# First convolution of a four-layer chain: four chunks of the second image loaded right behind the first image

### What does this kernel compute?

```python
# x: (16, 32, 256, 256) f32; each layer is x + f(groupnorm(x))
def _gn(v, G=16, eps=1e-5):
    g = v.reshape(B_, G, C_ // G, H_, W_)
    m = jnp.mean(g, axis=(2, 3, 4), keepdims=True)
    s = jnp.var(g, axis=(2, 3, 4), keepdims=True)
    return ((g - m) / jnp.sqrt(s + eps)).reshape(v.shape)

x = x + _L0_conv_ref(_gn(x), L0_conv_weight)      # 3x3 conv, weights +-1, divided by DIV  <- the change is here
x = x + _L1_conv_ref(_gn(x), weights1, weights2)  # 16x16 modes of a 2D FFT
x = x + _L2_conv_ref(_gn(x), w1, b1, w2, b2)      # depthwise 3x3 conv with predicted taps
x = x + _L3_conv_ref(_gn(x), W2, b2, W1, b1)      # skewed row LSTM over 256 + 255 steps
```

### What was edited?

Four of image 1's eight chunks are issued directly behind image 0's eight, with no wait. The other four are issued at the steps `h` = 0 to 3 of image 0, in place of chunks 0 to 3; at `h` = 4 to 7 nothing is loaded any more. The loads of the second image's other uses, and the second convolution block, stay.

```diff
+EARLY_CHUNKS = 4
...
             for j in range(NCH):
                 load_chunk(sp, src, u0, xa[u0], xa_loaded[u0], j)
+            if not second:
+                for j in range(EARLY_CHUNKS):
+                    load_chunk(sp, src, 1, xa[1], xa_loaded[1], j)
...
                     sp.wait_ge(evac, n * NGI + 4 + 2 * (h + 1))
                     if not second and h < NCH:
                         if n == 0:
-                            load_chunk(sp, src, 1, xa[1], xa_loaded[1], h)
+                            if h < NCH - EARLY_CHUNKS:
+                                load_chunk(sp, src, 1, xa[1], xa_loaded[1], EARLY_CHUNKS + h)
```

### What does the profiler show before the change?

The page is one execution under the profiler, slowest core; times in us unless marked ns, Lnnn a source line. Parts: engine busy times, 40 slices in busy tenths (PEclk is TensorE's granted clock), DMA queues, the critical chain, the costliest instruction groups (busy, mean ns, idle before and its releaser), DMA issues.

```text
span 1389.4 us, 17077 instructions; the slowest of 8 cores (1377.4 to 1389.4 us)
## 1 busy us (share of the span) xinstructions
PE 1160.4 (84%) x5794; PEld 684.9 (49%) x5794; DVE 701.7 (51%) x2394; ACT 513.6 (37%) x1512; POOL 442.0 (32%) x412
## 2 busy tenths in 40 slices
PE   0496899463579999997999988888989999999992
PEld 0232333233464444332665466444458888777772
DVE  4335322364472635322344444555556777777772
ACT  0021122130634141221233333333336666777662
POOL 0111111000451111120165664544444444444432
PEclk9998899765678999999699999999999999999996
DMA  9699599795965444784799221030300400402104
GB/s 200 143 314 276 138 293 315 153 287 97 200 128 146 110 114 116 179 205 103 114 199 193 40 35 28 0 61 0 57 5 1 62 1 1 62 1 38 25 1 61
DMA packets 267096, 156.38 MB, mean 113 GB/s; under 512 B 158752, under 2 KB 258656, under 8 KB 266976
## 3 DMA queue, kind: packets, MB, share of 16 engines
q1 hardware_dynamic: 210240, 86.05, 31.9%
q10 hardware_dynamic: 46400, 35.14, 9.8%
q0 software_dynamic: 10368, 34.09, 9.4%
HBM read 70.56 MB, written 50.59 MB: 87 GB/s over the span
## 4 chain that ended last, share of the span: by engine, by line
PE 20%; DVE 15%; ACT 12%; issue 3%; DMA 0%; POOL 0%; SPq 0%; DVEq 0%; POOLq 0%
PE sums_ls L1215 11%; DVE hid_ls L1345 6%; PE sums_ls L1172 5%; ACT vals_ls L1257 5%; PE vals_ls L1137 4%; DVE ig_ls L1330 3%; DVE cell_ls L1335 3%; ACT vals_ls L1265 3%; DVE vals_ls L1325 2%; ACT hid_ls L1270 2%; ACT gate_ls L1261 2%; DMA st_ls<-stats 0%; POOL chunk_ls L1404 0%; DVE hid_ls L1348 0%; DVE wx L1317 0%
## 5 line engine op out<-in xcount | busy, mean ns | idle before, releaser
L355 PE MATMUL cps_l<-xb_l,wf_l 128*64 128x512 f32 x744 | 338.8, 610 | 0.0
L1172 PE MATMUL sums_ls<-img_ls,wx 128*128 128x128 f32 (+25 forms) x1176 | 309.8, 390 | 0.0
L1215 PEld LDWEIGHTS sums_ls<-hid_ls,wh 128*128 128x128 f32 x1472 | 197.7, 193 | 185.4 <-DVE hid_ls L1345 97.7
L1215 PE MATMUL sums_ls<-hid_ls,wh 128*128 128x128 f32 (+18 forms) x1472 | 246.2, 289 | 44.0 <-DVE hid_ls L1345 22.4
L1404 POOL TENSOR_SCALAR chunk_ls<-hid_ls 64x512 f32<-64x512 f32 (+15 forms) x98 | 136.1, 1389 | 358.7 <-DVE hid_ls L1345 159.0
L1137 PE MATMUL vals_ls<-ones_ls,wh 128*128 128x272 f32 (+7 forms) x562 | 213.8, 486 | 4.4 <-POOL ones_ls L1388 4.4
L503 ACT ACTIVATE oc_l<-cps_l,nb_l 128x512 f32<-128x512 f32 x128 | 87.7, 687 | 317.2 <-PE cps_l L355 256.9
L1172 PEld LDWEIGHTS sums_ls<-img_ls,wx 128*128 128x128 f32 (+1 forms) x1176 | 195.5, 198 | 17.7 <-issue 12.2
L1345 DVE SCALAR_TENSOR_TENSOR hid_ls<-gate_ls,vals_ls 64x128 f32<-64x128 f32 (+18 forms) x624 | 147.8, 237 | 96.1 <-ACT vals_ls L1265 91.1
L1257 ACT ACTIVATE vals_ls<-sums_ls,bias 128x128 f32<-128x128 f32 (+18 forms) x368 | 114.9, 312 | 213.7 <-PE sums_ls L1215 206.4
L353 PE MATMUL cps_l<-xa,wf_l 128*64 128x512 f32 x384 | 183.2, 627 | 3.4 <-issue 2.9
(11 more groups left out here) (160 smaller groups left out, 899.9 us busy)
## 6 DMA issues: line engine op xcount, KB each, us to landing
x<-oc_l ACTq DMA_DIRECT2D x252, 128.0 KB, 2.9
xb_l<-xa POOLq DMA_DIRECT2D x64, 258.0 KB, 5.0
xb_l<-xa_l POOLq DMA_DIRECT2D x64, 258.0 KB, 3.8
out_dram<-chunk_ls SPq DMA_DIRECT2D x30, 512.0 KB, 9.4
img_ls<-x SPq DMA_DIRECT2D x16, 896.0 KB, 18.6
xa<-in_x_dram SPq DMA_DIRECT2D x32, 256.0 KB, 11.5
xa_l<-in_x_dram SPq DMA_DIRECT2D x32, 256.0 KB, 15.4
xa<-x SPq DMA_DIRECT2D x8, 1024.0 KB, 26.5
```

The costliest lines, as they stand in the source:

```text
L355: ins = nc.tensor.matmul(cps[2 * C:P, b], wf[u][:, dw], copy_b[:, :, dw:dw + W], **f)
L1172: nc.tensor.matmul(to[:, :, a - r0:b - r0], tile(wx[half], k)[used], x, start=a == r0, stop=True, skip_group_check=True)
L1215: nc.tensor.matmul(to[k], tile(wh, k), hid[:, (t - 1) % RING, r0:r1], start=False, stop=True, skip_group_check=True).then_inc(sums_ready[k ...
```

### What were the times without the change?

| | |
|---|---|
| median time | 1387.62 us |
| time of the profiled execution | 1391.3 us |
| its span, slowest core (5) | 1389.4 us |
| spans of the 8 cores | 1377.4 to 1389.4 us |
| TensorE busy over the span | 84% |
| first convolution block | about 0 to 252 us |
| image 1's loads issued by SyncE | 63.09 us to 124.4 us |
| first `xb` copy issued, first conv matmul | 49.70 us, 54.58 us |
| median from issue to landing of an `xb` copy out of image 0 (258 KB) | 7.1 us |

### Did it help?

New time over old: 0.992, so faster.

The changed kernel takes 1377.34 us (median of 8 runs) against 1388.09 us before (8 runs beside them). The ratio is 0.992, with a 95% interval of 0.9892 to 0.9948: 0.8% faster, about 11 us. The time lies in the forecast range of 1366 to 1383 us and 3.3 us above the forecast 1374 us.

A forecast was written before the change was run, and what follows sets the result against it. TensorE was taken to set the first convolution's pace, except for one 15.1 us wait for image 1's statistics. Sum: 15.1 - 1 + 2.6 - 3 = 13.7 us, so 1387.6 - 13.7 = 1374 us, range 1366 to 1383 us.

The forecast's parts named there:

- The wait of about 15 us: Behind bank (13, 0) of image 0, TensorE idles 15.1 us for image 1's statistics; forecast to shrink to about 1 us.
- The last chunk in by 110 to 124 us: Image 1's last chunk, loaded earlier, was expected at 110 to 124 us, in time for the statistics at step 13.
- 10 to 12 us of free DMA time: Before 80 us, free stretches of some 4, 1, 4 and 1 us of full DMA use bring work forward.
- The clock, 2.6 us: After the wait, six matmul pairs run 1.06 us each instead of 0.59 us at half clock; these 2.6 us go too.
- the first copies land 3 us later: First copies into xb share DMA engines with 4 MB of loads, taking 7.1 us; the convolution starts about 3 us later.
- The rest of the kernel moved forward as a whole: The rest of the kernel was said to have no clock of its own and to move forward as a whole.
- The way to the slower side: The xb copies queue behind the loads, the convolution's first steps wait 15 to 20 us, and the time ends at 1390 us.

### Why was the prediction right, and where one term was not?

**The wait of about 15 us goes.** The forecast was that TensorE's idle time behind bank (13, 0) of image 0 (the first half of step 13) comes from image 1 landing late, and that loads in the idle stretch of the DMA engines cut it to about 1 us. It is 0.45 us on the profiled core, and 0.5 us against 14.4 us as the median of the cores. The reason given is the right one. With no chunk early and all eight issued behind step 0, free of the later waits, the kernel took 1386.8 us against 1386.49 us and the idle time stayed at 14.1 us. With four chunks early but only behind the first copy, 10 us later, it stayed at 8.4 us and the kernel took 1381.88 us against 1386.49 us, which is not clear of the noise. So the main cause of the gain is that loads fill the stretch from 46 us to the end of step 0, when the DMA engines had been idle or half used: that removes 13.9 us of TensorE's idle time.

**The last chunk in by 110 to 124 us.** The last transfer of image 1 landed at 111.7 us as the median of the cores, where it had been 136.2 us, and VectorE waits for it no more. That is 24.5 us earlier, although the forecast counted only 10 to 12 us of free DMA time. It had left the rest to the loads taking their share sooner than the stores; the trace shows them alone on the engines up to 58 us, at 207 GB/s, ahead of the first copies. How much of the 24.5 us each part makes was not separated.

**The clock, 2.6 us.** Before, the granted clock on core 5 was 0.52 from 142.7 to 148.4 us, right behind the idle time, and 1.00 from there to 155 us; after, it is 1.00 from 140 to 160 us on core 1, and the matmuls run 0.59 us each. The sum from image 0's aggregate to image 1's first matmul shrank by 3.25 us more than start and wait explain, against the 2.6 us forecast. The slow pairs behind the idle time (six on core 1, whose starts are 0.85 us apart instead of 0.43 us) make about 2.5 us of it; the remainder is not worked out. In the kernel whose idle time was still 8.4 us hardly any of this came (0.35 us). The Trainium skill ("TensorE: Matmul & The Clock Gate", Part 1: The HAM clock gate) says that the clock falls to half when the engine has been idle and comes back once it is busy; the trace agrees, with 1.06 us and then 0.59 us for a matmul.

**The step that missed: the first copies land 3 us later.** That was the term of the sum that was mis-sized; it measured 6.15 us. The first convolution matmul of image 0 comes 14.5 us behind the aggregate of its statistics instead of 8.35 us. The forecast took 7.1 us, the median landing time of all 32 copies of image 0 before the change. From the first issue to the first matmul it had been 4.9 us, so by its own figures the delay would have been 2.2 us and not 3. In fact the first eight copies took 12.4 us (5.1 us before), and the second one, for which the first matmul waits, 10.2 us instead of 4.1 us. There are two parts. The copies' queue moved its first packet 6.8 us after the issue at 51.95 us, where it had been 1.3 us before. From then on it shared the engines with the loads: from 59 to 70 us it moved 609 packets against their 612, and with packets of 4 KB against 1 KB it had 79% of the engines' time against 26%. Both parts come from the loads in flight: with the loads held until the first pair had landed, the start was 8.35 us again.

What the first part goes with is how many load transfers of 256 KB SyncE has issued that have not landed. There were ten of them at the first copy's issue, and six landed before the copies' first packet. With two chunks early there were three, the engines were as full, and the first packet came 1.3 us after the issue, with a start of 9.8 us. Putting eight chunks early instead of four changed nothing here (a start of 14.65 us, 1376.59 us the time), but it is no trial of a longer queue: SyncE had issued 14 transfers of image 1 by then in both kernels, and about ten had not landed.

The Trainium skill ("DMA: Bandwidth & Descriptors", Queues, rings and completion order) says that each DMA engine takes turns between the queues that it has work for, a packet at a time. From 59 to 70 us the trace agrees, with 609 packets of the one queue and 612 of the other. By that rule alone a new queue should have its turn at once. With three load transfers ahead of it it nearly had (1.3 us); with ten ahead the trace differs for the first 6.8 us, and the measurement decides.

**The sum.** Forecast: 15.1 - 1 + 2.6 - 3 = 13.7 us. Measured: 13.9 + 3.25 - 6.15 = 11.0 us on the way to image 1's first matmul, and 10.75 us in the kernel's time. So what was removed came whole, and the price was twice as large. The rest of the kernel moved forward as a whole, as forecast. The way to the slower side (copies behind the whole backlog, 15 to 20 us late) came in part: the copies did stand behind loads issued before them, but the second one landed at 62.9 us, ahead of four such transfers that landed from 65.2 to 74.0 us, and SyncE had only about ten transfers under way at a time.

**Left open.** Where the loads ahead of the copies are held was not tried. A preparation of the copies that is slower whenever loads run is not it, since with two chunks early the first packet came 1.3 us after the issue, with the engines full of loads; loads that the engines had already taken would fit, but no run shows it.

### What carries over to other kernels?

Look for stretches in which the DMA engines idle ahead of a stretch in which they are full; a load that is ready to go belongs there, and it can be worth more than the small transfers that it delays: here 7.9 us less idle time against 6.15 us of delay. Size the early load so that little of it is left when the first urgent transfer is issued: two chunks, through about 4 us after that, delayed the first matmul by 1.5 us and kept the gain (1375.3 us), four delayed it by 6.15 us (1377.34 us). These two times are too close to rank, and with two chunks 2.3 us of the idle time stayed. Price a small transfer behind a running bulk load by its landing time in that situation, not by the median of the steady state.

### What did the runs show of the hardware that was not expected?

A copy on GpSimd's queue, issued into a running stream of loads of 1 KB packets at about 207 GB/s, moved its first packet 6.8 us after the issue, against 1.3 us with the engines free (6.1 to 6.9 us on the eight cores, with nine or ten load transfers of 256 KB issued and not landed). With three or four such transfers outstanding it moved after 1.3 to 1.6 us, although the loads filled the engines as well; the copies issued between 50 and 57 us then landed in 6.4 us.

SyncE had about ten transfers of 256 KB issued and not landed at a time, and issued the next about every 1.2 us, as one landed. More loads in the program therefore put no more of them ahead of a copy on another queue (copies landing in 12.1 us with eight chunks early against 12.4 us with four).

Once both queues moved, they moved equally many packets, so the queue with 4 KB packets had three times the engine time of the one with 1 KB packets. DMA queues of the changed kernel on core 1 from 59 to 70 us:

```profile
q0 software_dynamic: 609, 1.99, 79.2%
q1 hardware_dynamic: 612, 0.59, 25.5%
```

An idle time of 2.25 us on TensorE was enough for a stretch at half clock: with two chunks early, on core 1, it ended at 133.95 us, and from 135.6 to 138.8 us the granted clock was 0.50, with three pairs of matmuls at 1.06 us.
